# The line messages read a transposed map in the column directions, and the experts' weights become the moving operand

## What was changed

The column directions get a map of their own, `columns`, in which a column's 56 positions lie next to each other. While direction 1 runs, ScalarE copies each finished row into it, 64 floats apart; directions 2 and 3 then work on it as directions 0 and 1 do on `rows`. While direction 3 runs, GpSimd adds each finished column to the layer's input, and the separate additions go. Only the padding of the two maps is set to zero. In the experts the 4 pooled columns are loaded into TensorE and the weights are moved, 512 columns for the first product and 128 for each block of the second; the four experts of a group write to partitions 0, 32, 64 and 96. The hidden rows are turned by TensorE between the products, the up biases are loaded repeated for each image, there are four buffers for each kind of weight, and the result goes through DRAM to be laid out by expert.

```diff
-def scnn_stage(nc, y, wdir, direction):
-    rows, reverse = direction < 2, direction % 2 == 1
+def scnn_stage(nc, y, wdir, direction, columns=None, xr=None):
+    reverse = direction % 2 == 1
...
-        def line(g, at, first):
-            pair = y[:, 2 * g:2 * g + 2, :, :]
-            if rows:
-                return pair[:, :, bass.ds(at, 1), first:first + HW].rearrange("p b r w -> p b (r w)")
-            return pair.rearrange("p b r w -> p b w r")[:, :, bass.ds(at, 1), first:first + HW].rearrange("p b r w -> p b (r w)")
+        def line(lo, hi, at, first):
+            return y[:, lo:hi, bass.ds(at, 1), first:first + HW].rearrange("p b r w -> p b (r w)")
         def place(i, ahead):
             if reverse:
-                return i * -1 + (PAD + HW - 1 - ahead)
-            return i + (PAD + ahead)
+                return i * -1 + (HW - 1 - ahead)
+            return i + ahead
...
-                            m = pe.matmul(sums[:, g, 0:2 * HW], wdir[:, t, :], line(g, place(i, 0), t), start=(t == 0), stop=(t == 8))
+                            m = pe.matmul(sums[:, g, 0:2 * HW], wdir[:, t, :], line(2 * g, 2 * g + 2, place(i, 0), t),
+                                          start=(t == 0), stop=(t == 8))
...
+            if columns is not None:
+                @block.scalar
+                def _(act):
+                    def turn(at):
+                        act.copy(columns[:, :, :, bass.ds(at + PAD, 1)].rearrange("p b w r -> p b (w r)"),
+                                 line(0, B, at, PAD))
+                    turn(HW - 1)
+                    with act.Fori(0, HW - 1) as i:
+                        for g in range(2):
+                            act.wait_ge(updated[g], i + 2)
+                        turn(place(i, 1))
+            if xr is not None:
+                @block.gpsimd
+                def _(pool):
+                    def add(at):
+                        v = xr.rearrange("p b (r w) -> p b r w", w=HW)[:, :, :, bass.ds(at, 1)].rearrange("p b r w -> p b (r w)")
+                        pool.tensor_tensor(v, v, line(0, B, at, PAD), ALU.add)
+                    add(HW - 1)
+                    with pool.Fori(0, HW - 1) as i:
+                        for g in range(2):
+                            pool.wait_ge(updated[g], i + 2)
+                        add(place(i, 1))
...
-def experts_stage(nc, pooled, outs, w1, w2, w):
+def experts_stage(nc, pooled, outs, outs_dram, w1, w2, w):
     GE = 4
     NG = E // GE
     HC = HID // P
-    DOWN = 3
+    SLOTS = 4
+    Q = P // GE
     with ExitStack() as ctx:
         sb, ps, sem = opened(nc, ctx, "ex")
-        up = sb("up", [P, 2, GE, HID])
-        down = sb("down", [P, DOWN, GE, HC * P])
-        up_bias = sb("up_bias", [E, HID])
+        up = sb("up", [P, SLOTS, GE, HID])
+        down = sb("down", [P, SLOTS, GE, HC * P])
+        up_bias = sb("up_bias", [P, NG, HID])
         down_bias = sb("down_bias", [E, P])
-        hidden_bias = sb("hidden_bias", [P, E, HC])
-        biased = sb("biased", [P, 2, GE, HC, B])
-        hid = sb("hid", [P, 2, GE * HC * B])
-        col = sb("col", [P, B, E])
-        ps_h = ps("ps_h", [P, 2, 512])
-        ps_o = ps("ps_o", [P, 2, 512])
-        ps_t = ps("ps_t", [P, 512])
-        ps_b = ps("ps_b", [P, HC, E])
-        up_loaded = [sem("up_loaded0"), sem("up_loaded1")]
-        down_loaded = [sem(f"down_loaded{r}") for r in range(DOWN)]
-        bias_loaded, bias_turned, bias_ready = sem("bias_loaded"), sem("bias_turned"), sem("bias_ready")
-        hidden, added, grown, done, kept, turned = sem("hidden"), sem("added"), sem("grown"), sem("done"), sem("kept"), sem("turned")
+        biased = sb("biased", [P, 2, HID])
+        hid = sb("hid", [P, 2, HID])
+        column = sb("column", [P, 2, HC, GE, B])
+        res = sb("res", [B, E, P])
+        ps_h = ps("ps_h", [P, 2, HID])
+        ps_t = ps("ps_t", [P, 2, HC, P])
+        ps_o = ps("ps_o", [P, 2, GE, P])
...
-                sync.dma_start(up_bias[:, :], w1[:, P:P + 1, :].rearrange("e a h -> e (a h)")).then_inc(bias_loaded, 16)
-                sync.dma_start(down_bias[:, :], w2[:, HID:HID + 1, :].rearrange("e a o -> e (a o)")).then_inc(bias_loaded, 16)
                 for g in range(NG):
                     pick = slice(g * GE, (g + 1) * GE)
-                    wait(sync, hidden, g - 1)
-                    sync.dma_start(up[:, g % 2, :, :], w1v[0:P, pick, :]).then_inc(up_loaded[g % 2], 16)
-                    wait(sync, done, g - DOWN + 1)
-                    sync.dma_start(down[:, g % DOWN, :, :],
-                                   w2[pick, 0:HID, :].rearrange("e (p k) o -> p e (k o)", k=HC)).then_inc(down_loaded[g % DOWN], 16)
+                    wait(sync, hidden, g - SLOTS + 1)
+                    sync.dma_start(up[:, g % SLOTS, :, :], w1v[0:P, pick, :]).then_inc(up_loaded[g % SLOTS], 16)
+                    if g == 0:
+                        sync.wait_ge(cleared, 2)
+                        for q in range(GE):
+                            sync.dma_start(up_bias[q * Q:q * Q + B, :, :],
+                                           bias_rows[q].to_broadcast([B, NG, HID])).then_inc(bias_loaded, 16)
+                        sync.dma_start(down_bias[:, :], w2[:, HID:HID + 1, :].rearrange("e a o -> e (a o)")).then_inc(last_loaded, 16)
+                    wait(sync, done, g - SLOTS + 1)
+                    sync.dma_start(down[:, g % SLOTS, :, :],
+                                   w2[pick, 0:HID, :].rearrange("e (p k) o -> p e (k o)", k=HC)).then_inc(down_loaded[g % SLOTS], 16)
+                sync.wait_ge(saved, NG)
+                sync.dma_start(outs_dram, res[:, :, :]).then_inc(put, 16)
+                sync.wait_ge(put, 16)
+                sync.dma_start(outs, outs_dram.rearrange("b e o -> e b o")).then_inc(spread, 16)
...
-                def second(g):
-                    pe.wait_ge(down_loaded[g % DOWN], 16 * (g // DOWN + 1))
+                def first(g):
+                    pe.wait_ge(up_loaded[g % SLOTS], 16 * (g // SLOTS + 1))
+                    wait(pe, added, g - 1)
+                    for q in range(GE):
+                        m = pe.matmul(ps_h[q * Q:q * Q + B, g % 2, :], pooled[:, g * GE + q, :], up[:, g % SLOTS, q, :],
+                                      start=True, stop=True)
+                    m.then_inc(hidden, 1)
+                def turn(g):
                     pe.wait_ge(grown, g + 1)
                     wait(pe, kept, g - 1)
-                    for e in range(GE):
+                    for k in range(HC):
+                        m = pe.transpose(ps_t[:, g % 2, k, :], hid[:, g % 2, k::HC], w["ident"][:, :])
+                    m.then_inc(turned, 1)
+                def second(g):
+                    pe.wait_ge(down_loaded[g % SLOTS], 16 * (g // SLOTS + 1))
+                    pe.wait_ge(kept, g + 1)
+                    wait(pe, saved, g - 1)
+                    for q in range(GE):
                         for k in range(HC):
-                            m = pe.matmul(ps_o[:, g % 2, e * B:(e + 1) * B], down[:, g % DOWN, e, k * P:(k + 1) * P],
-                                          hid[:, g % 2, (e * HC + k) * B:(e * HC + k + 1) * B], start=(k == 0), stop=(k == HC - 1))
+                            m = pe.matmul(ps_o[0:B, g % 2, q, :], column[:, g % 2, k, q, :],
+                                          down[:, g % SLOTS, q, k * P:(k + 1) * P], start=(k == 0), stop=(k == HC - 1))
                     m.then_inc(done, 1)
-                pe.wait_ge(bias_loaded, 32)
-                for k in range(HC):
-                    m = pe.transpose(ps_b[:, k, :], up_bias[:, k::HC], w["ident"][0:E, 0:E])
-                m.then_inc(bias_turned, 1)
-                for g in range(NG):
-                    pe.wait_ge(up_loaded[g % 2], 16 * (g // 2 + 1))
-                    wait(pe, added, g - 1)
-                    for e in range(GE):
-                        for k in range(HC):
-                            m = pe.matmul(ps_h[:, g % 2, (e * HC + k) * B:(e * HC + k + 1) * B], up[:, g % 2, e, k::HC],
-                                          pooled[:, g * GE + e, :], start=True, stop=True)
-                    m.then_inc(hidden, 1)
-                    if g:
-                        second(g - 1)
-                second(NG - 1)
-                pe.wait_ge(kept, NG)
-                for b in range(B):
-                    m = pe.transpose(ps_t[0:E, b * P:(b + 1) * P], col[:, b, :], w["ident"][:, :])
-                m.then_inc(turned, 1)
+                pe.wait_ge(cleared, 3)
+                for g in range(NG + 2):
+                    if g < NG:
+                        first(g)
+                    if 1 <= g <= NG:
+                        turn(g - 1)
+                    if g >= 2:
+                        second(g - 2)
...
-                act.wait_ge(bias_turned, 1)
-                act.copy(hidden_bias[:, :, :].rearrange("p e k -> p k e"), ps_b[:, :, :]).then_inc(bias_ready, 1)
```

(94 more changed lines are left out.)

## What the kernel has to compute

```python
# layer 1: x = x + L1(_gn(x)); four passes over the map
def _propagate(x, w, axis, reverse):              # axis 2 (rows) for down, up; axis 3 (columns) for right, left
    xm = jnp.moveaxis(x, axis, 0)                 # reversed where reverse
    def step(prev, cur):
        new = cur + jax.nn.relu(_conv1d(prev, w)) # 128 x 128 channels, 9 taps along the line, padded by 4
        return (new, new)
    _, outs = jax.lax.scan(step, xm[0], xm[1:])
    ...
# layer 2: 64 experts (E) on pooled tokens, D = 128, H = 512, O = 128; the last row of each weight is a bias
h = jnp.concatenate([pooled.transpose(1, 0, 2), ones], axis=-1)            # (E, 4, 129)
h = jax.nn.gelu(jnp.einsum('ebd,edh->ebh', h, weight1), approximate=False)
h = jnp.concatenate([h, ones], axis=-1)
out = jnp.einsum('ebh,eho->ebo', h, weight2)
```

## Baseline

| what | value |
|---|---|
| median of three runs | 12295.36 us (12280.52 to 12306.38) |
| profiled execution, its own time | 12291.2 us |
| its span in the trace | 12289.5 us |
| PE (TensorE) busy | 9698.2 us, 79% |
| PEld (TensorE weight load) busy | 5681.5 us, 46% |
| DVE (VectorE) busy | 8778.9 us, 71% |
| ACT (ScalarE) busy | 5071.7 us, 41% |
| POOL (GpSimd) busy | 6332.2 us, 52% |
| matmul records of the line messages (L428) | 6444.3 to 7660.6 us after the span's start |
| experts' stage, first weight load issued to last addition | 10209.3 to 10445.3 us |

### Profiler output for the unedited kernel

One profiled execution on the slowest core, in us unless ns is written; L12 is line 12 of the kernel. 1 busy time (PEld: TensorE's weight loads), 2 busy tenths in 40 slices (PEclk: granted clock), 3 DMA queues, 4 the chain that ended last, 5 costly groups with the idle time before them and its releaser, 6 DMA issues. The chain is left out here.

```text
span 12289.5 us, 120623 instructions
## 1 busy us (share of the span) xinstructions
PE 9698.2 (79%) x33920; PEld 5681.5 (46%) x33920; DVE 8778.9 (71%) x9319; ACT 5071.7 (41%) x9072; POOL 6332.2 (52%) x3944
## 2 busy tenths in 40 slices
PE   6777667777677776777759999898989799777777
PEld 2333333333333333333329999555555558334343
DVE  7999979999699996999961111272727281878878
ACT  4555445554355553555520000555646460312312
POOL 6999849999499994999940000000000000523523
PEclk8999989999799997999979999898989795676576
DMA  3333224333233331333310000000000003000000
GB/s 102 99 115 103 86 73 121 95 119 92 72 97 120 93 122 47 113 101 116 98 70 0 0 0 20 7 5 8 5 8 5 8 0 118 11 13 5 9 13 5
DMA packets 248697, 705.24 MB, mean 57 GB/s; under 512 B 28498, under 2 KB 36762, under 8 KB 243939
## 3 DMA queue, kind: packets, MB, share of 16 engines
q1 hardware_dynamic: 248258, 700.34, 18.3%
HBM read 664.91 MB, written 35.32 MB: 57 GB/s over the span
## 5 line engine op out<-in xcount | busy, mean ns | idle before, releaser
L812 POOL TENSOR_TENSOR sc_g<-sc_h,sc_cs 128x784 f32<-128x784 f32 x2048 | 3754.3, 1853 | 242.7 <-DVE sc_h L768 209.9
L591 PE MATMUL sc_ps_y<-sc_g,ident 128*128 128x392 f32 x8192 | 3291.6, 540 | 111.9 <-DVE y L741 98.7
L591 PEld LDWEIGHTS sc_ps_y<-sc_g,ident 128*128 128x128 f32 x8192 | 1582.8, 207 | 1328.5 <-issue 425.6
L768 DVE TENSOR_TENSOR_SCAN sc_h<-sc_a,sc_state,sc_slot 128x784 f32<-128x784 f32 x1152 | 2127.6, 1847 | 49.7 <-ACT sc_a L663 8.8
L805 POOL TENSOR_TENSOR sc_dbu<-sc_du,sc_bs 128x784 f32<-128x784 f32 x896 | 1666.8, 1860 | 92.8 <-DVE sc_du L731 92.8
L768 DVE TENSOR_TENSOR_SCAN sc_h<-sc_slot,sc_state,sc_dbu 128x784 f32<-128x784 f32 x896 | 1641.7, 1832 | 33.4 <-POOL sc_dbu L805 29.5
L582 PE MATMUL sc_slot<-sc_stk,w_sel 96*128 96x512 bf16 (+1 forms) x2304 | 612.1, 349 | 1257.5 <-DVE sc_h L768 1257.3
L663 ACT ACTIVATE sc_slot<-sc_delta,w_A 128x784 f32<-128x784 f32 x896 | 822.6, 918 | 1221.7 <-DVE sc_h L768 1219.8
L428 PE MATMUL sp_sums<-maps,w_scnn 128*128 x7920 | 1211.7, 323 | 8.5 <-DVE sp_mark L435 8.5
L428 PEld LDWEIGHTS sp_sums<-maps,w_scnn 128*128 128x128 f32 x7920 | 1210.7, 200 | 9.3 <-issue 9.3
L749 DVE TENSOR_TENSOR sc_slot<-sc_du,sc_slot 128x784 f32<-128x784 f32 x1152 | 1107.6, 961 | 124.4 <-PE sc_slot L582 124.2
(11 more groups left out here) (304 smaller groups left out, 13525.1 us busy)
## 6 DMA issues: line engine op xcount, KB each, us to landing
sc_cs<-scan_rows SPq DMA_DIRECT2D x1024, 392.0 KB, 3.9
sc_bs<-scan_rows SPq DMA_DIRECT2D x448, 392.0 KB, 4.8
ex_up<-in_w SPq DMA_DIRECT2D x16, 1024.0 KB, 4.9
ex_down<-in_w SPq DMA_DIRECT2D x16, 1024.0 KB, 5.2
xb<-in_x SPq DMA_DIRECT2D x8, 1568.0 KB, 6.6
scan_rows<-sc_xs SPq DMA_DIRECT2D x64, 98.0 KB, 1.8
x_after_layer<-so_res SPq DMA_DIRECT2D x28, 224.0 KB, 1.9
xr<-x_after_layer SPq DMA_DIRECT2D x1, 6272.0 KB, 23.4
```

Of the source, the lines that this page charges most:

```text
L591: m = pe.matmul(ps_y[:, j, 0:HCH], w["ident"][:, :], g[:, i % GR, j * HCH:(j + 1) * HCH], start=(n == 0), stop=(n == NST - 1))
L768: dve.tensor_tensor_scan(h[:, i % HR, order], decays[:, order], inputs[:, order], state[:, k, s:s + 1], ALU.mult, ALU.add).then_inc(h_read ...
L812: pool.tensor_tensor(g[:, i % GR, :], h[:, i % HR, :], cs[:, n, :], ALU.mult).then_inc(g_ready, 1)
```

## Timing with the edit

New time over old: 0.9653, so faster.

The changed kernel takes 11874.08 us in the median of four runs (11858.38 to 11875.12); before it took 12299.67 us in four. The ratio is 0.9653, 95% interval 0.9637 to 0.967: 426 us less, where 410 us had been forecast by the predicted time and 406 us by the sum. The profiled execution took 11858.38 us, its span 11856.8 us.

What follows compares the result with a forecast made beforehand. TensorE was taken to bound the kernel in both changed places, the line messages and the experts. Savings of 319 + 10 + 2 + 75 = 406 us went with a forecast of 11,890 us, range 11,835 to 11,975.

Steps and rivals of the forecast that it cites:

- the sum: Whole kernel: savings of 319 + 10 + 2 + 75 = 406 us.
- The column directions will run at the rate of the row directions: Directions 2 and 3 of the line messages: 80.5 ns less for each of 1980 records, twice 159 us, 319 us.
- The prediction's rival: Column directions: rate not from the operand's stride, 319 us unsaved; with experts at half clock about 12,335 us; slower: chance 0.02.
- The turning copies and the moved additions stay off the path: Line messages: ScalarE's copies and GpSimd's additions are short beside a step of 4 us, so cost nothing.
- The smaller memset gives 10 us, the hidden additions 2 us: Around the line messages: the 13.7 us memset shrinks to padding, about 10 us less; hiding the last additions, about 2 us.
- The experts' stream will run at the row directions' rate: Experts: 131,000 columns at 1.0 ns each take 131 us; at half clock the stream would take about 290 us.
- The experts' stage will take 160 us, 75 us less: Experts: 131 us of columns, some 10 us of transposes, 20 us at start and end; about 160 us.
- TensorE ends last, not the loads: Experts: 33.5 MB need 109 us at 308 GB/s, so TensorE, not the loads, still ends last.
- the experts' term: Experts' stage: the 75 us saving within the forecast's 406 us.

## Afterwards

### Why the prediction was right, and one term of it was not

The main cause of the measured 426 us is the layout that TensorE's moving operand is read from in the two column directions. They ran at 193 ns a matmul record, at full clock and with no gap, because each of the 56 positions lay 64 floats from the last; laid next to each other they run at 112 ns, and that is 320 us. With the stride given back to TensorE alone, one direction ran at 193 ns again; with the stride given to VectorE's updates alone it stayed at 112 ns. So it was the operand's reads, and no waiting between the engines.

Point by point:

- *The column directions will run at the rate of the row directions, 319 us less.* Right: 320.2 us. What made it safe is that the kernel already held the control: the same matmuls, at the same clock, with contiguous lines. The prediction's rival, that the rate came from something other than the stride, is refuted.
- *The turning copies and the moved additions stay off the path.* Right: ScalarE spent 31 us and GpSimd 41 us in a direction of about 220 us, and TensorE's rate was that of the direction without them.
- *The smaller memset gives 10 us, the hidden additions 2 us.* Right: 10.1 and 2.6 us.
- *The experts' stream will run at the row directions' rate, so at full clock.* Right in the main: 0.92 in the middle of the stage against 0.50 before (0.50 in its first 10 us, 1.00 after 20). Before, TensorE was busy all the time too, but moved 4 columns a matmul.
- *The experts' stage will take 160 us, 75 us less.* This is the term that was mis-sized: it took 139.5 us, 96.5 us less. The sum had 131 us for two products at 1.0 ns a column, 10 us of transposes and 20 us at start and end. Measured were 21.5 us for the first product instead of 65.5, 58.9 us for the second instead of 65.5, 12.7 us of transposes, and 52.2 us in which TensorE had nothing to do, instead of 20 (the three busy times overlap by 5.8 us). Two errors partly cancelled, so the total came out nearer than its terms did, by luck.
- The first error: the columns of the four experts were added up, as if they passed one after another. They write to partitions 0, 32, 64 and 96, and pass together. With all four writing to the same partitions, the first product took 62.8 us, close to the sum's 65.5, and the stage 170.4 us. The Trainium skill (TensorE: Matmul & The Clock Gate, Part 3: Packing small matmuls) says that matmuls on different 32-column tiles of the array run concurrently, the column tile being picked by the partition where the output starts; the traces agree, with 1.24 us a group against 3.6.
- The second error: the start takes 34.2 us in which TensorE has nothing to do, and the trip through DRAM at the end another 10.3 us. The up biases go repeated to partitions 0 to 3, 32 to 35, 64 to 67 and 96 to 99. Their issue, and that of all loads behind them, waits 8.3 us until VectorE has set their buffer to zero. Then, from 9881 to 9901 us after the span's start, the queues move 88 to 97 GB/s, against 361 GB/s in the middle. VectorE waits 21.6 us for the biases, and TensorE 24.3 us for the second group's up weights, which land 4.6 us after them. That these loads are slow because the biases reach few partitions is argued and was not tried.
- *TensorE ends last, not the loads, which need 109 us at 308 GB/s.* Not at the start, where TensorE waits for loads. Right for the middle, though narrowly: the loads waited 57.2 us in all for TensorE to free a down buffer, but the queues were busy for 0.97 of the time. They were also faster than 308 GB/s, up to 409 GB/s; a group's 2.1 MB in 5.54 us are 379 GB/s.

Of the experts' 96.5 us, 31 us come from the four experts' writing to different partitions: with the same partitions for all, the stage took 170.4 us. The other 66 us come from the rest of the new stage, above all from the weights as the moving operand and from the clock that TensorE was then granted; no run tells these two apart.

The total of 406 us was within 20 us of the measured 426 us, and nearly all of that gap is the experts' term.

### What to carry to other kernels

When the same matmul runs at two rates in one kernel at the same granted clock, compare the steps of its moving operands: in float32 a step of 2 took no longer here and a step of 4 took 80% longer. A transposing copy on an idle engine, a step behind the producer line by line, can take the step away at no cost: here ScalarE's 31 us of copies hid beside a direction of 220 us. When counting the columns of small products, ask first whether they write to different quarters of the partitions: four that do took 21.5 us together here, where one after another they took 62.8 us. And look at what a new layout needs before its products can start: here TensorE had no work for 34 us while the buffer of the biases was set to zero and the first loads landed.

### What the runs showed of the hardware

- The price of a step saturates: a record of 112 columns took 112 ns contiguous, 111.5 at a step of 2 floats, 151.6 at 3, 200.3 at 4, 204.0 at 8, 193 at 64. The Trainium skill (Advanced Engine Details and Errata, SBUF Cachelines) says that SBUF has lines of 16 bytes and that two hits on a line are needed to absorb the access latency; the rows agree, since step 2 has two hits a line, step 3 four hits in three lines and step 4 one.
- VectorE's update of 128 x 112 took 0.27 us on contiguous lines, 0.39 us at a step of 64 floats, and 0.55 us when TensorE read the same map at that step as well.
- A record's cost per column is not the same everywhere: in the experts' stage, with 4 stationary columns, it was 0.86 ns for 512 columns (eight records in 3.53 us on one quarter of the partitions) and 0.85 for 128 (109 ns), against 1.0 for the 112 columns of a line, with 128 stationary columns; the granted clock was 0.98 or more in all three.
- Stages that no kernel here changes are not equally long in each execution. From the first matmul of the layer normalisation after the line messages to the first load of the experts it was 2512.6 us in the profiled execution of the changed kernel, 2514.1 before, 2519.4 with the four experts on the same partitions, 2540.6 with the steps of 2 to 8, 2544.4 with the stride given back, and 2553.8 with the line messages changed alone. TensorE was granted 0.89 of its clock there in the three shorter ones and 0.87 or 0.88 in the three longer ones, where it was busy for 26 to 38 us more than in the changed kernel; what made the clock differ is not shown. That moves a single run by up to 41 us, and it is why the experts' gain is read from their stage (96.5 us) rather than from the difference of medians (87 us).
